# The kernels of a state-space layer and batch 0 of attention set up in one stage

**Profile.** How to read it: one execution, slowest core, us unless ns; L and a number is a source line. 1 busy time by engine, 2 the same in 40 slices (tenths; PEclk the granted TensorE clock), 3 DMA queues, 4 the chain that set the end, 5 groups by cost and what they waited for, 6 DMA issues and landing times. The chain is left out here.

```text
span 1778.9 us, 34017 instructions
## 1 busy us (share of the span) xinstructions
PE 1460.5 (82%) x10370; PEld 916.3 (52%) x10370; DVE 1343.4 (76%) x4534; ACT 883.6 (50%) x1751; POOL 867.8 (49%) x1251
## 2 busy tenths in 40 slices
PE   0559478888888888888888487899998787999996
PEld 0458223333333333333333243788887443988885
DVE  7970477887888878888876386688887676788886
ACT  7442145555565555555555354444443554444442
POOL 0540223333333333333332275888785467888783
PEclk9999679999999999999999798999999898999998
DMA  2011311111111111111110300000000000000001
GB/s 100 0 24 24 104 37 41 36 46 48 48 42 38 47 48 48 48 48 48 42 45 8 115 25 18 7 1 0 0 0 25 25 1 1 1 0 0 0 7 43
DMA packets 87046, 55.01 MB, mean 31 GB/s; under 512 B 26288, under 2 KB 85040, under 8 KB 86576
## 3 DMA queue, kind: packets, MB, share of 16 engines
q1 hardware_dynamic: 86960, 53.97, 11.1%
HBM read 18.80 MB, written 9.44 MB: 16 GB/s over the span
## 5 line engine op out<-in xcount | busy, mean ns | idle before, releaser
L596 DVE CUSTOM_DVE_ANT_0 fill_ps<-fill_ps,mask_bf 128x512 f32<-128x512 f32 (+3 forms) x1024 | 473.9, 521 | 58.9 <-PE fill_ps L738 56.9
L487 ACT ACTIVATE p_sb<-tile_ps 128x1024 f32<-128x1024 f32 x320 | 327.2, 1023 | 223.8 <-PE tile_ps L762 223.8
L436 POOL TENSOR_SCALAR_AFFINE_SELECT p_sb<-p_sb 128x256 f32<-128x256 f32 (+1 forms) x448 | 191.0, 442 | 453.2 <-ACT p_sb L487 452.8
L777 PE MATMUL o_ps<-p_sb,v_aug 128*32 128x512 f32 (+3 forms) x2048 | 195.2, 454 | 3.9 <-POOL p_sb L436 3.7
L1809 PE MATMUL z_ps<-fold,dft 128*128 128x128 f32 x1536 | 186.3, 279 | 8.5 <-POOL fold L1423 8.5
L1809 PEld LDWEIGHTS z_ps<-fold,dft 128*128 128x128 f32 x1536 | 180.9, 196 | 9.6 <-POOL fold L1423 8.9
L1770 PE MATMUL z_ps<-ew,xmT 128*128 128x512 f32 x256 | 151.6, 677 | 29.9 <-DVE odd L1627 18.5
L1818 PE MATMUL w_ps<-wout,yg 128*128 (+1 forms) x512 | 153.5, 400 | 20.9 <-ACT yg L1537 10.1
L738 PE MATMUL fill_ps<-ks,qs 62*128 62x512 bf16 (+3 forms) x1024 | 137.2, 307 | 28.7 <-DVE mx L596 18.6
L596 DVE DVE_READ_ACCUMULATOR2_ANT mx<- 128x1 f32 x1024 | 144.8, 141 | 0.0
L762 PE MATMUL tile_ps<-qs,ks 64*128 64x512 bf16 (+3 forms) x1024 | 126.9, 306 | 19.4 <-ACT p_sb L487 18.0
(11 more groups left out here) (191 smaller groups left out, 2990.1 us busy)
## 6 DMA issues: line engine op xcount, KB each, us to landing
qs<-parts SPq DMA_DIRECT2D x96, 128.0 KB, 2.4
ks<-parts SPq DMA_DIRECT2D x96, 128.0 KB, 2.4
x_sb<-in_x SPq DMA_DIRECT2D x16, 256.0 KB, 2.9
x_scratch<-x SPq DMA_DIRECT2D x16, 256.0 KB, 2.3
kdft<-in_kdft SPq DMA_DIRECT2D x1, 2304.0 KB, 8.6
qs<-mrow SPq DMA_DIRECT2D x128, 4.0 KB
xin<-x_scratch SPq DMA_DIRECT2D x16, 128.0 KB, 2.2
xin<-x_scratch SPq DMA_DIRECT2D x32, 64.0 KB, 2.1
```

Of the source, the lines that this page charges most:

```text
L436: last = nc.gpsimd.affine_select(out=blk, in_=blk, compare_op=ALU.is_ge, fill=0.0, base=0, pattern=[[0, 4 if i == 4 else 2], [way, P]], ch ...
L487: nc.scalar.activation(p_sb[:, k % 2, i], tile_ps[:, :, :], ACT.Exp).then_inc(exped, 1)
L596: last = nc.vector.tensor_tensor_reduce(src, src, mask_bf[:, qb % 2, S - width:S], 1.0, LOWEST, ALU.add, ALU.max, mx[:, g % 2, 2 * b + pr, ...
L777: last = mm(o_ps[32 * j:32 * j + 32, i * P:S], v_aug[:, ppar, i, pk * HG + j, :], p_sb[:, pk % 2, t, b, col:col + S - i * P], start=i == 0 ...
```

**Old kernel.**

- median of three runs: 1783.57 us (1782.82 to 1786.47)
- profiled execution: 1780.69 us
- its span: 1778.9 us
- PE / DVE / ACT / POOL busy, share of the span: 82% / 76% / 50% / 49%

**Computes.**

```python
# input x: [16, 512, 128]
xn = layernorm(x)
x = x + attn(xn, W_qkv, W_o) + bitnet_ffn(xn, W1, b1, W2, b2)   # 16 heads of 8, causal, ALiBi
xn = layernorm(x)
x = x + s4d(xn, ...) + top1_experts(xn, ...)                      # 4 S4D layers, 8 experts

# in each S4D layer (N = 32 modes, H = 128 channels, L = 512 lags); only this part depends on no x:
dt = exp(log_dt);  A = -exp(A_re_log) + 1j * A_im;  dtA = A * dt[:, None]
C = (C_re + 1j * C_im) * (expm1(dtA) / A)
K = 2.0 * einsum('hn,hnl->hl', C, exp(dtA[:, :, None] * l)).real
kf = rfft(K, n=2 * L);  y = irfft(rfft(z) * kf)[..., :L] + z * D_skip;  ...
```

**Modification.** The first two stages become one block, `conv_and_attention`. The tables are now held whole, for all channels. ScalarE writes the angles (in turns) of both tables, one activation for each lag step, as it already wrote the exponentials. VectorE rounds and multiplies them; the coefficient now multiplies the table of 16 steps and no longer the one of 32, and GpSimd has no part in it. K is moved from `k_out` to `k_lh` by copies across partitions (12 on VectorE and 4 on ScalarE for each pair of layers) in place of the trip through DRAM and the transposes. Even frequencies are transformed from sums and differences of K's halves, so 26 matmuls of 128x256 take the place of 36 for each pair. The setup of attention and the projections of batch 0 stand between the chunks. The transforms of the second pair and the four bias sums stand in slot 0. The multiplication of `kf` by the norm's weight stands behind the last slot. Buffers of the early part share their memory with those of attention (`early` is closed before the rest is allocated), and `qs`, `ks` are two tiles each.

```diff
-    kt = np.concatenate([a1, bb, a2], 1)
-    c["kdft"] = np.ascontiguousarray(kt.reshape(C, P, 9 * P).transpose(1, 0, 2)).astype(np.float32)
+    odd_freq = np.concatenate([a1[:, 2 * P:], bb[:, 2 * P:]], 1)
+    even_freq = np.concatenate([a1[:, :2 * P], bb[:, :2 * P], a2], 1)[:S // 2]
+    c["kdft_odd"] = np.ascontiguousarray(odd_freq.reshape(C, P, 4 * P).transpose(1, 0, 2)).astype(np.float32)
+    c["kdft_even"] = np.ascontiguousarray(even_freq.reshape(C // 2, P, 5 * P).transpose(1, 0, 2)).astype(np.float32)
...
-def attention(nc, io, x1_dram, NB=B):
+def conv_and_attention(nc, io, x1_dram, kf, bias_y, NB=B):
...
+        with ExitStack() as early:
+            def eb(name, shape, dt=FP32):
+                return early.enter_context(nc.sbuf_tensor(name, shape, dt))
+            k_out = eb("k_out", [P, LP, 2, D // 4, NB_])
+            k_lh = eb("k_lh", [P, LP, C, 2, D])
+            k_fold = eb("k_fold", [P, 2, C // 2, 2, D])
+            kdft_odd = eb("kdft_odd", [P, C, 4 * P])
+            kdft_even = eb("kdft_even", [P, C // 2, 5 * P])
+            prefix = eb("prefix", [P, C, S])
+            tab_u = eb("tab_u", [P, LP, D, NA])
+            tab_v = eb("tab_v", [P, LP, D, NB_])
+            ex_u = eb("ex_u", [P, LP, D, NA])
+            ex_v = eb("ex_v", [P, LP, D, NB_])
+            s_v = eb("s_v", [P, 2, QW * NB_])
+            par_in = eb("par_in", [P, 5, LP, D])
+            tmp = eb("tmp", [P, 13, LP, D])
+        near = k_fold[:, :, :, :, :].rearrange("p s c l d -> p (s c l d)")
+        p_sb = sb("p_sb", [P, 2, TILES, 2, S])
+        pad = sb("pad", [P, 256])
...
+        BANKS = (1, 3, 0, 2, 4)
+        LATE = [("transform", p) for p in range(len(BANKS))] + [("bias", lay) for lay in range(NL)]
...
+        def k_move(lp, i, q, lo, hi):
+            src = k_out[32 * i:32 * i + 32, lp, :, lo * GR:hi * GR, :].rearrange("p l g (c q) -> p c l g q", q=4)[:, :, :, :, q]
+            dst = k_lh[32 * q:32 * q + 32, lp].rearrange("p c l (g i) -> p c l g i", i=4)[:, :, :, lo * GR:hi * GR, i]
+            return dst, src
...
+            if not back:
+                for i, late in enumerate(LATE[5 * g:5 * g + 5]):
+                    m[i].append(late)
...
+                def first_tables(self):
+                    X, Y = tmp[:, 1], tmp[:, 2]
...
+                    act.wait_ge(turn_ready, 1)
+                    for b in range(NB_):
+                        last = nc.scalar.activation(tab_v[:, :, :, b], Y, ACT.Copy, scale=float(NA * b))
+                    last.then_inc(turns, 1)
+                    for a in range(NA):
+                        last = nc.scalar.activation(tab_u[:, :, :, a], Y, ACT.Identity, bias=phase[:, 0:1], scale=float(a))
+                    last.then_inc(turns, 1)
+                    for b in range(NB_):
+                        last = nc.scalar.activation(ex_v[:, :, :, b], X, ACT.Exp, scale=float(NA * b))
+                    last.then_inc(ex_ready, 1)
+                    for a in range(NA):
+                        last = nc.scalar.activation(ex_u[:, :, :, a], X, ACT.Exp, scale=float(a))
+                    last.then_inc(ex_ready, 1)
+                def sines(self, ci):
+                    v, u = (channels(t, ci).rearrange("p h e -> p (h e)") for t in (tab_v, tab_u))
+                    act.wait_ge(v_angles, ci + 1)
+                    if ci >= 2:
+                        act.wait_ge(sine_used, ci - 1)
+                    nc.scalar.activation(s_v[:, ci % 2], v, ACT.Sin, scale=-2 * PI)
+                    nc.scalar.activation(v, v, ACT.Sin, scale=PI).then_inc(half_sine, 1)
+                    act.wait_ge(half_sine, ci + 1)
+                    nc.scalar.activation(v, v, ACT.Square).then_inc(squared, 1)
+                    act.wait_ge(u_angles, ci + 1)
+                    nc.scalar.activation(u, u, ACT.Sin, scale=-2 * PI).then_inc(u_sine, 1)
+                def take_k(self, ci):
+                    lp, q = chunks[ci]
+                    act.wait_ge(k_put, ci + 1)
+                    for i in range(4):
+                        rows = slice(32 * i, 32 * i + 32)
+                        src = k_ps[ci % 2][rows, :, :].rearrange("p l (g e) -> p l g e", e=4 * NB_)
+                        last = nc.scalar.activation(k_out[rows, lp, :, q * GR:(q + 1) * GR, :],
+                                                    src[:, :, :, i * NB_:(i + 1) * NB_], ACT.Copy)
+                    last.then_inc(k_taken, 1)
+                def keep_k(self, lp, lo, hi):
+                    act.wait_ge(k_taken, QN * lp + hi)
+                    for i in range(4):
+                        dst, src = k_move(lp, i, i, lo, hi)
+                        last = nc.scalar.activation(dst, src, ACT.Copy)
+                    last.then_inc(k_kept, 1)
+                def take_transform(self, lp, p):
+                    j, pair = BANKS[p], slice(2 * lp, 2 * lp + 2)
+                    act.wait_ge(f_put, at(lp, len(BANKS), p + 1))
+                    n = min(2, 9 - 2 * j)
+                    src = f_ps[:, (len(BANKS) * lp + p) % 2, 0:n * 2 * D].rearrange("p (c l d) -> p l c d", c=n, l=2)
+                    last = nc.scalar.activation(kf[:, pair, 2 * j:2 * j + n, :], src, ACT.Copy)
+                    if j < 2:
+                        last = nc.scalar.activation(kf[:, pair, 8 + max(1, 2 * j):10 + 2 * j, :], src[:, :, 1 - j:2, :], ACT.Copy)
+                    last.then_inc(f_taken, 1)
...
+                def begin(self):
+                    self.first_tables()
+                    for ci in range(4):
+                        self.sines(ci)
+                    for ci in range(4, N_CH - 1):
+                        self.sines(ci)
+                        self.take_k(ci - 4)
+                    self.take_k(3)
+                    self.keep_k(0, 0, QN)
+                    self.take_xT(0, 0)
+                    self.sines(N_CH - 1)
+                    act.wait_ge(t_loaded, 16 * 6)
+                    self.take_k(4)
+                    self.high(0, 0)
+                    self.take_k(5)
+                    self.take_transform(0, 0)
+                    self.take_transform(0, 1)
+                    self.mid(0, 0)
+                    self.take_k(6)
+                    self.keep_k(1, 0, QN - 1)
+                    self.high(0, 1)
+                    self.mid(0, 1)
+                    self.take_transform(0, 2)
+                    self.take_transform(0, 3)
+                    self.take_k(7)
+                    self.keep_k(1, QN - 1, QN)
+                    self.gamma_sums()
+                    self.take_transform(0, 4)
...
+                def angles(self, ci):
+                    for t, done, which in ((tab_v, v_angles, 1), (tab_u, u_angles, 2)):
+                        a = channels(t, ci).rearrange("p h e -> p (h e)")
+                        n = near[:, 0:a.shape[1]]
+                        if ci == 0:
+                            dve.wait_ge(turns, which)
+                        self.ts(n, a, MAGIC, None, ALU.add)
+                        self.stt(a, n, -MAGIC, a, ALU.add, ALU.subtract, done)
+                def tables_of(self, ci):
+                    lp, q = chunks[ci]
+                    v, u = channels(tab_v, ci), channels(tab_u, ci)
+                    coef = lambda i: tmp[:, i, lp, q * QW:(q + 1) * QW].unsqueeze(2).to_broadcast([P, QW, NB_])
+                    s3 = s_v[:, ci % 2].rearrange("p (h b) -> p h b", b=NB_)
+                    dve.wait_ge(squared, ci + 1)
+                    self.stt(v, v, -0.5, coef(7), ALU.add, ALU.mult)
+                    self.tt(s3, s3, coef(3), ALU.mult)
+                    self.tt(v, v, s3, ALU.add, sine_used)
+                    if ci == 0:
+                        dve.wait_ge(ex_ready, 2)
+                    nc.vector.tensor_tensor(v, v, channels(ex_v, ci), ALU.mult).then_inc(v_ready, 1)
+                    dve.wait_ge(u_sine, ci + 1)
+                    nc.vector.tensor_tensor(u, u, channels(ex_u, ci), ALU.mult).then_inc(tables, 1)
+                def move_k(self, lp, lo, hi):
+                    dve.wait_ge(k_taken, QN * lp + hi)
+                    for i in range(4):
+                        for q in range(4):
+                            if i != q:
+                                dst, src = k_move(lp, i, q, lo, hi)
+                                last = nc.vector.tensor_copy(dst, src)
+                    last.then_inc(k_moved, 1)
+                def fold_k(self, lp, moves):
+                    dve.wait_ge(k_moved, moves)
+                    dve.wait_ge(k_kept, moves)
+                    if lp == 0:
+                        dve.wait_ge(t_loaded, 16 * 6)
+                    zero = k_lh[0:1, lp, 0]
+                    nc.vector.tensor_tensor(zero, zero, skip[0:1, :, 2 * lp:2 * lp + 2].rearrange("p d l -> p l d"), ALU.add).then_inc(k_ready, 1)
+                    dve.wait_ge(k_ready, lp + 1)
+                    if lp > 0:
+                        dve.wait_ge(f_put, len(BANKS) * lp)
```

(152 more changed lines are left out.)

554 lines of the change are left out of this document (156 added, 398 removed).

**Estimate beforehand.** It took the prologue before the first row maximum as bounding, paced by TensorE after the first table: 1783.6 - 69 + 7 + 5 = 1727, trimmed to 1724 us for overlapping products; 1704 to 1748 for eight times in ten.

**After the run.** The edit saved 3.6% of the run time.

The kernel takes 1720.78 us (median of four runs, 1716.59 to 1723.26), against 1784.40 us of the kernel before timed with it. The ratio is 0.9644, 95% interval 0.9621 to 0.9668: 3.6% faster. The profiled execution took 1716.59 us and has a span of 1714.8 us, 64.1 us less than before's 1778.9.

What follows compares the result with a forecast made beforehand.

Steps and rivals of the forecast that it cites:

- a pure prologue: Before batch 0's first row maximum, at 218.97 us: nothing of attention can begin earlier; forecast near 150, 69 us earlier.
- The rival: All sixteen attention slots: new buffer placement slows each by 5 us, 80 us together, ending about 1805; slower overall given 4%.
- Columns by ScalarE up to about 56, first table near 65: New prologue: ScalarE's 96 table columns take about 43 us from near 12; sines and first table end near 65.
- VectorE's table work of about 4 us a chunk: New prologue's chunks: VectorE's table work about 4 us each, estimated from 0.69 us for 128x512.
- then TensorE paces: the products, 50.3 us: Prologue after the first table: TensorE sets the pace, with products 50.3 us, transforms 12 us and projections 3 us.
- some us: Products in the prologue: if alternating row halves overlap on TensorE, some us less, so 1724 instead of 1727.
- Its 10 us for rounding, folding and the norm: Prologue's end: rounding the weights, the last fold and batch 1's norm leave about 10 us before the first row maximum.
- 140 forecast for 121.6: Prologue: tables, products, half the transforms, projections and TensorE's holds end at 140, before the last 10 us.
- Trip through DRAM: Prologue of the kernel before: the DRAM trip, the transposes and a second setup follow the chunks in series; no separate size.
- the forecast had 10: Between the prologue's chunks: VectorE's copies and folds estimated to hold TensorE for 10 us.
- 7 us in slot 0: Slot 0: the other pair's transforms (12 us) and bias sums (about 5), about half hidden by VectorE's row maxima, cost 7.
- 5 us for the weighting of kf: End of the attention stage: weighting of kf, 6.9 us, stands behind the last store and gives back 5.

**Why the prediction was right, and where it missed.**

The change made the kernel 63.6 us faster (1784.40 to 1720.78), where 60 had been forecast. The main cause is a shorter prologue: the first row maximum of batch 0, before which no batch can begin, moved from 218.97 us to 140.50. Behind the last product of the tables, 79.0 us of serial work became 20.2. Undone alone, the overlap (attention's setup, the second pair's transforms and bias sums and the weighting of kf back in series, all else as changed; 1747.46 us) cost 26.7 us of the 62 us measured there. The other 35 us are the cheaper tables, products, transforms and the copies in place of the trip through DRAM, with 25.2 us of them reached by the end of the last product; no run splits them further.

Point by point:

- **The path.** The forecast took the stretch up to the first row maximum as a pure prologue, every microsecond of which counts. That was right. The rival, that new buffer places slow each attention slot, did not come: first to last store took 681.43 us before and 681.33 after.
- **The tables.** Columns by ScalarE up to about 56, first table near 65: they ended at 57.0, and the first product started at 64.3. VectorE's table work of about 4 us a chunk was 3.92 us. That GpSimd's work had slowed VectorE was shown in the kernel before: with GpSimd's three multiplications of a chunk done by VectorE, a chunk fell from 12.57 to 11.20 us. The Trainium skill, "SBUF — State Buffer", section "SBUF: two separate sides", says the two engines share a pair of ports as an exclusive lock; the trace agrees, with the same 128x512 tensor_scalar at 2.45 us beside GpSimd and 0.49 without, and it ended 0.3 us behind the GpSimd operation that it overlapped.
- **The step that missed: "then TensorE paces: the products, 50.3 us".** They took 26.1 us: chunks of 3.68 us, the last two of 2.00, where a chunk had taken 6.29. The forecast named alternating row halves as worth "some us" and left the term whole. With the order alone swapped back a chunk took 6.29 again and all of them 41.3 us, and in the kernel before alternating alone gave 3.68. So 15.2 us of the records are the order's; the other 9.0 are mostly the last two chunks, which ran at TensorE's higher level. The Trainium skill, "TensorE: Matmul & The Clock Gate", section "The mechanism" (packing small matmuls), says a weight load overlaps a running matmul only when their row groups differ; the pace agrees. Single records of the trace show matmuls starting in pairs, 7 ns apart and one pair every 213 ns, when the halves alternate, and one every 213 ns when they do not. The records of weight loads overlap those of matmuls in both orders (and the ends of matmuls are modelled), so which overlap it is the trace does not show. And TensorE was not the pacer: swapped back, the kernel took 1725.96 us, 5.2 us more, not the 15.2 that the records differ by; between the first product and the last transform of the first pair TensorE waited 14.8 us for VectorE and ScalarE. Alternating in the kernel before gave nothing sure (ratio 0.9992, 0.9982 to 1.0003).
- **The tail of the prologue.** Its 10 us for rounding, folding and the norm were 18.9, from 121.6 to 140.5: the copies of the second pair's lags, 11.28 us on VectorE with TensorE waiting, were not counted there. The two misses have opposite signs: 140 forecast for 121.6, then 10 for 18.9. That they made 150 of what was 140.5 is in part luck.
- **Trip through DRAM.** The forecast had it in series. In the trace of before, the second pair's stores were issued from 141.16 and its load at 148.90, beside transforms that ran from 139.92 to 157.1. Only the transposes and their copy, from 162.56 to 164.78, stood between. The copies that took its place are on the path now. No term of the sum hung on this. The copies for the first pair and their fold stood between the chunks as forecast, where TensorE waited 8.8 us (the forecast had 10).
- **What is given back.** 7 us in slot 0 for the second pair's transforms and bias sums (half of the forecast's own 17 us would be 8.5): 7.5 (first row maximum to first store 92.52 us before, 100.00 after, 92.47 with them put ahead of slot 0). Standing beside batch 0 still pays: ahead of it they cost 8.5 us more in all. 5 us for the weighting of kf behind the last slot: 4.2. The last stage gave back 2.8 us more, unforeseen and without a shown cause.

The sum was thus -69 + 7 + 5 and up to -3, and came out as -78.5 + 7.5 - 0.1 + 4.2 + 2.8 = -64.1 of the spans.

**What to carry to other kernels.**

Price a prologue by stations (last product, first row maximum, first store), not by an engine's busy time: taking 15 us off TensorE's products gave 5 us here, and moving whole blocks of work out of the series gave 27. Work put beside a later stage is not free, but it costs what that stage's other engines don't hide: 7.5 us in place of 18.5. Before giving a slow engine a share of a fast one's work, look whether the fast one's operations grow longer beside it, here from 0.49 to 2.45 us.

**What the runs showed of the hardware.**

- The same records of TensorE ran at two speeds in a stretch for which the views give a granted clock of 1.00. In the changed kernel 32 records of products took 3.68 us at 98.36 and 2.00 at 111.83; a projection took 2.07 at 101.97 and 1.12 at 113.76. In the kernel before the same projection took 2.07 us at 203.07, where the granted clock is 0.50. A view by stretches of 10 us (columns: length, busy us of PE, PEld, DVE, ACT and POOL with their counts, granted clock, DMA share, GB/s):

```profile
100.00:110.00 10.00, 10.00 (x46) 7.98 (x45) 6.69 (x9) 3.77 (x9) 0.00 (x0) 1.00 0.01 2
110.00:120.00 10.00, 10.00 (x90) 8.26 (x89) 1.60 (x4) 6.35 (x13) 1.39 (x2) 1.00 0.29 79
120.00:130.00 10.00, 1.96 (x12) 1.31 (x10) 9.71 (x21) 5.38 (x16) 4.94 (x3) 0.65 0.46 131
130.00:140.00 10.00, 6.68 (x20) 5.14 (x21) 8.37 (x26) 0.00 (x0) 2.24 (x2) 0.50 0.00 1
```

  The trace explains it: its first record of the clock is at 105.84 us (full speed, 2.4 GHz), and ahead of a first record the views fill in 1.00. The durations change there, while TensorE had worked without a gap from 98.36 on. With the row halves in order the first record is at 109.72, and a chunk took 6.29 us ahead of it and 3.39 behind; in the kernel before it is at 142.75, behind the last product. So the products at 3.68 and 6.29 us ran at the lower level, 1.2 GHz. The next record, 0.50, is at 122.90, 1.3 us after TensorE had run out of work, and full speed is back at 139.97. Ahead of a trace's first record of the clock the duration is what counts for a sum, not the 1.00 of the views.
- A kernel changed in its first stage alone had a slower loop in another stage. With 24 more operations on VectorE ahead of it, the six rounds of the loop brought 28 packets on an instruction queue in place of 3, and most second batches took 51.5 us in place of 46.8. The Trainium skill, "Runtime: NRT & Kernel Launch", section "Instruction fetch mechanics", says that a taken branch to a target outside the pages that an engine holds forces a fetch before execution goes on; the packets and the waits agree with that, while the one shift that was tried, by 216 instructions, changed nothing. Whoever compares kernels that differ ahead of a loop should look at that queue's packets first.
